# Expert rows written to token order by an indirect store, read back by plain loads, and twelve shared sequences among layer 1's expert tiles

## The edit

The list of layer l now holds, for each slot, the number `k * 4096 + token` (k is 0 or 1, which of the token's two experts it is), and for slots that no token takes a row number of a spare area. From it come the token to gather (`slot_tok`, the low 12 bits) and the row to store to (`slot_row`). GpSimd stores each tile's result with an indirect DMA to that row, seven tiles behind its gathers; SyncE's plain tile stores are gone. The later gathers are replaced by SyncE's plain loads of 256 KB, one for each k and sequence, issued once all tiles concerned are stored. The tables that gave each token its slot (`table_slots`) are left out. Twelve shared sequences, one every six turns from turn 2, go among layer 1's tiles, and four come behind; `finish` of sequences 0 to 7 stands at turns 49 to 70, that of the others among and behind the late ones.

```diff
@@ -34,9 +34,10 @@
 PAD = -NH % AHEAD
 PAD0 = -NJ % AHEAD
 N1 = 2 * NH
-UPS = {20: 0, 38: 1, 46: 2, 51: 3, 56: 4, 61: 5, 66: 6, 71: 7}
+UPS = {2 + 6 * n: n for n in range(12)}
+FINALS = {NH + 10 + 3 * n: n for n in range(NSEQ // 2)}
 EARLY = len(UPS)
-FINALS_AT = NH + 8
+BEHIND = 7
 MH, MP, MS, TAPS = 4, 64, 64, 4
 I0, I1S, I1 = 512, 256, 128
...
@@ -151,9 +152,8 @@
 
 
     end = N1 + 3
-    finals = {FINALS_AT + 5 + 4 * n: n for n in range(EARLY)}
     for t in range(end):
-        yield t, [tile(t - k) for k in range(4)], *(None if n is None else of(n) for n in (UPS.get(t), UPS.get(t - 1), finals.get(t)))
+        yield t, [tile(t - k) for k in range(4)], *(None if n is None else of(n) for n in (UPS.get(t), UPS.get(t - 1), FINALS.get(t)))
...
@@ -206,8 +206,8 @@
 
 
     xn_rows = [nc.dram_tensor(f"xn_rows{l}", (NTOK, D), F32, kind="Internal").ap() for l in range(2)]
-    lists = nc.dram_tensor("lists", (E * NTOK, 1), I32, kind="Internal").ap()
-    y_rows = [nc.dram_tensor(f"y_rows{l}", (n * P, D), F32, kind="Internal").ap() for l, n in enumerate((NJ, NH, NH))]
+    lists = [nc.dram_tensor(f"lists{l}", (E * NTOK, 1), I32, kind="Internal").ap() for l in range(2)]
+    y_rows = [nc.dram_tensor(f"y_rows{g}", (TOPK * NTOK + E * NTOK, D), F32, kind="Internal").ap() for g in range(3)]
...
@@ -409,7 +409,7 @@
             ("sg", 1, "scalar"), ("h", 2, "vector"), ("dn", 2, "tensor"), ("yo", 2, "scalar"))}
         x["wu"], x["u"] = ev(f"expert_wu"), ev(f"expert_u", 1, 1, "tensor")
         x["got"] = [ev(f"expert_got{v}", 0, 16, None, (b + RING - 1 - v) // RING) for v in range(RING)]
-        x["out"] = [ev(f"expert_out{v}", 1, 16, "sync", (b + RING - 1 - v) // RING) for v in range(RING)]
+        x["out"] = [ev(f"expert_out{v}", 0, 16, None, (b + RING - 1 - v) // RING) for v in range(RING)]
         return x
...
@@ -443,7 +443,7 @@
 
     PARTS = [Part(0, 0, 0, NT, NJ, 0, 0, bank[6], 0),
              Part(1, 1, 0, NT // 2, NH, 0, 0, bank[4], 64),
-             Part(2, 1, NT // 2, NT // 2, NH, NH, NH + PAD, bank[3], 0)]
+             Part(2, 1, NT // 2, NT // 2, NH, NH, NH + PAD, bank[5], 0)]
     s_nop = sem("unfused_wait")
...
@@ -568,25 +569,28 @@
                     N[0]["stored"][v].wait(eng, NSEQ // len(XN0) - 1)
             eng.dma_start(wdn0[:, e, :, :], a["dn0"][e].rearrange("(c p) n -> p c n", p=P)).then_inc(s_wdn0, 16)
 
-        def store_xn(l):
-            def body(r):
-                N[l]["xn"].wait(eng, r.n)
-                rows = xn_rows[l].rearrange("(t p) d -> p t d", p=P)
-                N[l]["stored"][r.u].mark(eng.dma_start(rows[:, bass.ds(r.n * CH, CH), :], XN[r.u][:, :, :]))
-            rounds(eng, NSEQ, body)
-
-        def store_y(l, r):
-            EX[l]["yo"].wait(eng, r.n)
-            half = int(l == 1 and r.n >= NH)
-            rows = y_rows[l + half].rearrange("(j p) d -> p j d", p=P)
-            EX[l]["out"][r.v].mark(eng.dma_start(rows[:, bass.ds(r.n - half * NH, 1), :], YO[r.v].unsqueeze(1)))
+        def store_xn1(r):
+            N[1]["xn"].wait(eng, r.n)
+            rows = xn_rows[1].rearrange("(t p) d -> p t d", p=P)
+            N[1]["stored"][r.u].mark(eng.dma_start(rows[:, r.n * CH:(r.n + 1) * CH, :], XN[r.u][:, :, :]))
+
+        def y_of(g, n, k):
+            first = k * NTOK + n * SEQ
+            return y_rows[g][first:first + SEQ, :].rearrange("(c p) d -> p c d", p=P)
+
+        def stored_tiles(l, last):
+
+            for v in range(RING):
+                EX[l]["out"][v].wait(eng, (last - v) // RING)
+
+        def load_y0(r):
+            A["comb"].wait(eng, r.n, 2)
+            for k in range(TOPK):
+                A["y"][r.u][k].mark(eng.dma_start((Y1, Y2)[k][r.u], y_of(0, r.n, k)))
 
         eng.wait_ge(s_scratch, 1)
         eng.dma_start(w_in[:, :, :], a["w_in"].rearrange("(k p) n -> p k n", p=P)).then_inc(s_w_in, 16)
         eng.dma_start(w_out[:, :, :], a["w_out"].rearrange("(k p) n -> p k n", p=P)).then_inc(s_w_out, 16)
-        for j in range(NJ):
-            store_y(0, tile(j, NJ))
-
         EX[0]["wu"].wait(eng, NJ - 1)
         eng.dma_start(w_r1, a["gate1"].rearrange("(k p) n -> p k n", p=P)).then_inc(s_l1a, 16)
         eng.dma_start(w_qkv, a["qkv"].rearrange("(k p) n -> p k n", p=P)).then_inc(s_l1a, 16)
@@ -598,19 +602,30 @@
             eng.dma_start(wgu1[:, e, :, 0:I1], a["wg1"][e].rearrange("(k p) n -> p k n", p=P)).then_inc(s_l1b, 16)
             eng.dma_start(wgu1[:, e, :, I1:2 * I1], a["wu1"][e].rearrange("(k p) n -> p k n", p=P)).then_inc(s_l1b, 16)
         eng.dma_start(wdn1, a["wd1"].rearrange("e p n -> p e n")).then_inc(s_l1b, 16)
-        store_xn(1)
+        stored_tiles(0, NJ - 1)
+        load_y0(of(0))
+        load_y0(of(1))
+        for n in range(NSEQ):
+            store_xn1(of(n))
+            if of(n + 2):
+                load_y0(of(n + 2))
+
+        def load_y1(r):
+            u = r.n % YDEEP
+            if r.n >= YDEEP:
+                FC.wait(eng, r.n, YDEEP)
+            for k in range(TOPK):
+                FY[u].mark(eng.dma_start(YF[u][k], y_of(1 + r.n // (NSEQ // 2), r.n, k)))
 
         def store_out(r):
             FC.wait(eng, r.n)
             FO[r.u].mark(eng.dma_start(x_out[:, bass.ds(r.n * CH, CH), :], X[:, bass.ds(r.n * CH, CH), :]))
-        stored = 0
-        for j in range(N1):
-            store_y(1, tile(j))
-            if j > FINALS_AT + 8 and (j - FINALS_AT) % 4 == 1 and stored < EARLY:
-                store_out(of(stored))
-                stored += 1
-        for n in range(stored, NSEQ):
-            store_out(of(n))
+        for half in range(2):
+            stored_tiles(1, (half + 1) * NH - 1)
+            for n in range(half * NSEQ // 2, (half + 1) * NSEQ // 2):
+                load_y1(of(n))
+            for n in range(half * NSEQ // 2, (half + 1) * NSEQ // 2):
+                store_out(of(n))
         for u in range(2):
             FO[u].wait(eng, NSEQ // 2 - 1)
...
@@ -665,14 +680,14 @@
             g = 0 if l == 0 else 1 + m // (NSEQ // 4)
             for q in range(part * TB * TOPK // parts, (part + 1) * TB * TOPK // parts):
                 k, t = q // TB, m * TB + q % TB
-                eng.indirect_dma_start(lists, bass.IndirectOffsetOnAxis(slot_l[:, k, t:t + 1], 0),
-                                       tok_i[:, t:t + 1], None).then_inc(s_scat[g], 16)
+                eng.indirect_dma_start(lists[l], bass.IndirectOffsetOnAxis(slot_l[:, k, t:t + 1], 0),
+                                       tok_i[:, k, t:t + 1], None).then_inc(s_scat[g], 16)
 
         def fetch_lists(g):
             n = PARTS[g].tiles
             eng.wait_ge(s_scat[g], 16 * PARTS[g].count * TOPK)
             eng.wait_ge(s_lidx, g + 1)
-            eng.indirect_dma_start(list_i[0:n, :], None, lists.rearrange("(b n) o -> b (n o)", n=P),
+            eng.indirect_dma_start(list_i[0:n, :], None, lists[PARTS[g].l].rearrange("(b n) o -> b (n o)", n=P),
                                    bass.IndirectOffsetOnAxis(tx_i[0:n, :], 0)).then_inc(s_list, 16)
...
@@ -718,11 +733,21 @@
             x["got"][j % RING].mark(eng.indirect_dma_start(
                 XG[j % RING], None, xn_rows[l], bass.IndirectOffsetOnAxis(slot_tok[:, j:j + 1], 0)))
 
+        def store_tile(l, j):
+
+            x, g = EX[l], 0 if l == 0 else 1 + j // NH
+            x["yo"].wait(eng, j)
+            x["out"][j % RING].mark(eng.indirect_dma_start(
+                y_rows[g], bass.IndirectOffsetOnAxis(slot_row[:, j:j + 1], 0), YO[j % RING], None))
+
         eng.wait_ge(s_slots, 1)
         for v in range(len(XN0)):
             N[0]["stored"][v].wait(eng, NSEQ // len(XN0) - 1)
-        for j in range(NJ):
-            gather_tile(0, j)
+        for j in range(NJ + BEHIND):
+            if j < NJ:
+                gather_tile(0, j)
+            if j >= BEHIND:
+                store_tile(0, j - BEHIND)
         EX[0]["wu"].wait(eng, NJ - 1)
         for u in range(2):
...
@@ -731,19 +756,6 @@
         eng.memset(NM.rearrange("p c j q -> p (c j q)"), 0.0).then_inc(s_fill, 1)
         eng.wait_ge(s_sp, 4)
         EX[0]["dn"].wait(eng, NJ - 1)
-
-        def fetch_row(r, q):
-            c, k = q // TOPK, q % TOPK
-            t = r.n * CH + c
-            if q == 0:
-                A["comb"].wait(eng, r.n, 2)
-            A["y"][r.u][q].mark(eng.indirect_dma_start(
-                (Y1, Y2)[k][r.u][:, c, :], None, y_rows[0], bass.IndirectOffsetOnAxis(slot_i[k][:, t:t + 1], 0)))
-
-        for v in range(RING):
-            EX[0]["out"][v].wait(eng, (NJ - 1 - v) // RING)
-        for q in range(CH * TOPK):
-            fetch_row(of(0), q)
         pipelined(eng, NSEQ, 2, mamba)
...
@@ -755,15 +767,13 @@
                                         pattern=[[0, 2], [1, P]], channel_multiplier=-1)
             A["sel"][h].mark(ins)
 
-        def attention(fetch, c, a, b, d):
+        def attention(c, a, b, d):
             m, part = ((a.n - 3) // 2, (a.n - 3) % 2) if a and a.n > 2 else (None, 0)
```

(102 more changed lines are left out.)

## The program it belongs to

```python
    x = L0_attn_u
    xn = _layernorm(x, axis=-1)
    x = x + _L0_attn_ref(xn, ...) + _L0_ffn_ref(xn, ...)   # mamba; experts of inner width 512
    xn = _layernorm(x, axis=-1)
    x = x + _L1_attn_ref(xn, ...) + _L1_ffn_ref(xn, ...)    # causal attention, 16 heads; experts of inner width 128
    return x

    # both feed-forward parts: a shared one for every token, and the two best of eight experts
    y = jnp.einsum('te,eth->th', cw, eo)
    shared = jax.nn.silu(xf @ sg) * (xf @ su) @ sd
    return (y + shared).reshape(b, s, h)
```

## Where the time went without the edit

| | us |
|---|---|
| median of three runs | 1488.12 (1485.55 to 1495.28) |
| the profiled execution's own time | 1489.11 |
| its span in the trace | 1487.4 |
| TensorE busy (matmuls) | 1402.7 (94%) |
| VectorE busy | 823.2 (55%) |
| GpSimd busy | 580.6 (39%) |
| ScalarE busy | 517.5 (35%) |
| chain of work that ended last, share on TensorE | 83% |
| gathers of tiles (149 indirect DMAs), GpSimd | 142.1 busy |
| scatters of token numbers (128 indirect DMAs), GpSimd | 125.4 busy |

### One profiled run, no edit

The page is one execution under the profiler, slowest core; times in us unless marked ns, Lnnn a source line. Parts: engine busy times, 40 slices in busy tenths (PEclk is TensorE's granted clock), DMA queues, the critical chain, the costliest instruction groups (busy, mean ns, idle before and its releaser), DMA issues.

```text
span 1487.4 us, 29576 instructions
## 1 busy us (share of the span) xinstructions
PE 1402.7 (94%) x10753; PEld 1132.6 (76%) x10753; DVE 823.2 (55%) x2307; ACT 517.5 (35%) x1099; POOL 580.6 (39%) x762
## 2 busy tenths in 40 slices
PE   7997799999999999899999889999999997999997
PEld 6886688999999999766666556666666664898886
DVE  4554434433343334378888767677777763434545
ACT  2221113222222222233333245555555553554431
POOL 2354422111111111122222436656566445547756
PEclk9999899999999999999999899999999999999999
DMA  5897712111111112230000111111111000444554
GB/s 181 140 106 63 103 25 75 47 51 51 47 47 50 51 44 50 72 103 1 0 0 0 40 40 44 26 41 30 37 30 38 9 9 16 138 136 147 166 149 145
DMA packets 73185, 94.75 MB, mean 64 GB/s; under 512 B 14878, under 2 KB 61368, under 8 KB 73057
## 3 DMA queue, kind: packets, MB, share of 16 engines
q1 hardware_dynamic: 55440, 56.54, 17.2%
q0 software_dynamic: 17616, 36.48, 9.7%
HBM read 60.66 MB, written 32.31 MB: 63 GB/s over the span
## 4 chain that ended last, share of the span: by engine, by line
PE 83%; DVE 6%; DMA 4%; issue 2%; POOL 2%; ACT 1%; another core or an unknown queue 1%; POOLq 0%; DVEq 0%; ACTq 0%
PE score L1634 47%; PE mixed L1634 19%; PE side L1634 11%; DMA xn_rows<-ARENA 3%; PE side L1837 2%; POOL ARENA L783 2%; DVE WGU L1485 2%; PE side L1644 1%; PE mixed L2004 1%; DVE stats L1041 1%; PE side L1997 1%; DVE X L1510 1%; PE side L1783 1%; PE side L1902 0%
## 5 line engine op out<-in xcount | busy, mean ns | idle before, releaser
L718 POOL DMA_INDIRECT XN<-xn_rows,slot_tok x149 | 142.1, 954 | 366.5 <-PE side L1837 341.6
L1634 PE MATMUL score<-xT,HT 128*128 128x128 f32 x1136 | 208.4, 275 | 0.0
L1485 DVE TENSOR_REDUCE WGU<-score 128x2 f32<-128x256 f32 (+1 forms) x256 | 131.0, 554 | 98.5 <-PE score L1634 98.2
L1634 PEld LDWEIGHTS score<-xT,HT 128*128 128x128 f32 x1136 | 166.9, 192 | 0.0
L754 POOL TENSOR_SCALAR_AFFINE_SELECT ARENA<-ARENA 128x256 f32<-128x256 f32 x256 | 104.8, 433 | 137.0 <-ACT ARENA L955 135.3
L955 ACT ACTIVATE ARENA<-score 128x768 f32<-128x768 f32 x128 | 103.8, 811 | 137.3 <-PE score L1634 136.4
L668 POOL DMA_INDIRECT lists<-token_no,w_in x128 | 125.4, 980 | 58.3 <-issue 31.0
L1634 PE MATMUL score<-ARENA 32*128 32x256 f32 (+1 forms) x2048 | 124.6, 348 | 12.8 <-DVE WGU L1485 7.6
L1634 PE MATMUL mixed<-ARENA,HT 128*128 x568 | 134.2, 380 | 0.0
L925 ACT ACTIVATE sh_gu<-mixed 128x256 f32<-128x256 f32 x149 | 57.1, 383 | 218.8 <-PE mixed L1634 218.8
L1284 DVE TENSOR_TENSOR HT<-sh_gu,score 128x128 f32<-128x128 f32 (+1 forms) x149 | 71.2, 478 | 112.0 <-issue 57.5
(11 more groups left out here) (252 smaller groups left out, 2718.0 us busy)
## 6 DMA issues: line engine op xcount, KB each, us to landing
y_rows<-sh_gu SPq DMA_DIRECT2D x149, 128.0 KB
WGU<-in_gu SPq DMA_DIRECT2D x8, 1024.0 KB
xn_rows<-XN SPq DMA_DIRECT2D x24, 256.0 KB
X<-in_u SPq DMA_DIRECT2D x16, 256.0 KB, 5.8
ARENA<-in_dn SPq DMA_DIRECT2D x8, 512.0 KB, 16.3
out<-X SPq DMA_DIRECT2D x16, 256.0 KB, 2.7
XN<-xn_rows,slot_tok POOLq DMA_INDIRECT x149, 2.8
xn_rows<-ARENA SPq DMA_DIRECT2D x8, 256.0 KB
```

Of the source, the lines that this page charges most:

```text
L718: x["got"][j % RING].mark(eng.indirect_dma_start(XG[j % RING], None, xn_rows[l], bass.IndirectOffsetOnAxis(slot_tok[:, j:j + 1], 0)))
L1485: ins = eng.tensor_reduce(o, score[:, 2 * h:2 * h + 2, c * P:(2 * c + 1) * P], AX.X, ALU.max, negate=True)
L1634: return eng.matmul(o, l, r, start=start, stop=stop)
```

## A guess before measuring

It took TensorE and GpSimd as evenly loaded, layer 1's tiles ending near 1455 us, 1462 with 6 us coupling loss; then 19 us sequences, 8 us finishing and 3 us store gave 1491, less attention's 2: 1489 us, between 1471 and 1507.

## Measured

The edit cost 1.1% of the run time.

| | before | after |
|---|---|---|
| median of 13 runs each, us | 1489.76 (1473.39 to 1497.89) | 1504.15 (1498.29 to 1516.5) |
| ratio, 95% interval | | 1.0108 (1.0074 to 1.0142) |
| the profiled execution's own time, us | 1489.11 | 1512.27 |
| its span in the trace, us | 1487.4 | 1509.6 |
| GpSimd busy, us | 580.6 | 606.8 |

The kernel became slower by 1.1%, some 14 to 16 us. Two stretches tell where. Take as the *tile stage* the time from TensorE's first transpose of a gathered tile in layer 1 to the start of the last tile's store, and as the *tail* all that comes after. The first fence is the timeline of the kernel before (start us, us, engine and line, what), the second one's rows are of the changed kernel.

What follows compares the result with a forecast made beforehand.

Steps and rivals of the forecast that it cites:

- four sequences 19 us: Layer 1's tile stage: four shared sequences moved into it add about 19 us of TensorE work, ending the tiles at about 1456.
- the coupling of TensorE and GpSimd: Layer 1's tiles: two evenly loaded engines, coupled by a ring of four, lose about 6 us more, to 1462 us.
- 195 us from GpSimd's first gathers: Layer 1's tiles: 78 gathers and 78 stores, 156 x 1.25 us from before 1265 us, end near 1455 us.
- its 29: Behind the tiles, 1462 to 1491 us: four sequences on TensorE 19 us, six finishing steps 8 us, an output store 3 us.
- the 2 us for attention: Attention stage: four row gathers fewer per sequence on GpSimd gain only 2 us, as TensorE is nearly full there.
- The rival that was named: Layer 1's tiles: GpSimd's pair paces them and stops at inserted sequences, 1510 us; slower by over 1% was given 0.22.
- Its first half: Layer 1's tiles: GpSimd's pair of gather and store, every 2.5 us, really paces the tiles.
- Its second half: Layer 1's tiles: GpSimd stops at each inserted sequence too, about 1 us in six tiles more, 13 us in all.
- The chain of 32 gathers: Behind layer 1's tiles: expert-row gathers every 1.25 us, 1440.3 to 1480.2 us; the change takes these 40 us away.
- the six finishing steps: Tail, on VectorE behind the last four sequences: an estimated 8 us, from 1481 to 1489 us.
- Layer 0's stores: Layer 0's expert tiles: paced by TensorE, so a second indirect DMA for each tile should be hidden.
- 20 to 30: SyncE's 256 KB loads replacing the late gathers: 20 to 30 us for 4 MB, overlapping the late sequences.

## Looking back

### Why the prediction was right in its range and wrong in its centre

The prediction gave 1489 us, next to no change, with a range of 1471 to 1507; measured were 1504.15 us, a ratio of 1.0108 (1.0074 to 1.0142). The range held the time near its upper end, the forecast of no change did not hold. In what follows the *tile stage* is the time from TensorE's first transpose of a tile in layer 1 to the start of the last tile's store, the *tail* all behind it.

**The main cause.** With the tile stores moved to it, GpSimd has to issue two indirect DMAs for each of layer 1's tiles, one every 1.28 us, and 78 pairs at 2.56 us are 200 us. That is longer than TensorE needs for the tiles and twelve shared sequences together, which with GpSimd's stores gone took 190.5 us. The stage grew by 33.3 us and the tail shrank by 17.7, and the difference of 15.6 us is the slowdown. All durations in us, the stretches from one trace each:

| kernel | tile stage | tail | both | ratio to before |
|---|---|---|---|---|
| before | 173.3 | 49.8 | 223.1 | 1 |
| the change | 206.6 | 32.1 | 238.7 | 1.0108 |
| the change, eight shared sequences instead of twelve | 205.2 | 47.1 | 252.3 | 1.0164 |
| before with twelve shared sequences | 193.6 | 50.0 | 243.6 | 1.0134 |
| the change, layer 1's stores by SyncE, loads spread | 190.5 | 33.8 | 224.3 | 1.0016 |
| the change, loads spread only | 201.3 | 31.9 | 233.2 | 1.0085 |

Taking four sequences of TensorE's work out of the stage left it at 205.2 us. Taking the stores off GpSimd, with the loads spread in both, took 10.8 us of the stage away, and the kernel then took 1.0016 (0.9979 to 1.0053) of the time of before, against 1.0085 (1.0045 to 1.0125) with them. The windows of the whole stage show both engines: the change, the change with its loads spread, and that one with SyncE's stores. Columns: window, its length, busy us (and instructions) of TensorE's matmuls, its weight loads, VectorE, ScalarE and GpSimd, granted clock, share of the DMA engines, GB/s.

```profile
1270.90:1477.50 206.60, 193.64 (x1237) 171.82 (x1238) 83.89 (x234) 83.28 (x260) 150.15 (x152) 0.98 0.39 127
1245.12:1446.40 201.28, 190.72 (x1237) 169.56 (x1238) 84.38 (x234) 82.95 (x260) 150.54 (x151) 1.00 0.41 130
1259.36:1449.90 190.54, 186.22 (x1228) 168.60 (x1229) 82.31 (x233) 83.75 (x259) 70.78 (x74) 1.00 0.44 138
```

With 0.30 us behind each instruction GpSimd's own work is 196 us in the first two, so it waited some 11 and 5 us there; in the third it is 93 us.

Step by step the 33.3 us that the stage grew by are 17.2 for four sequences more on TensorE (173.3 to 190.5), 10.8 for GpSimd's stores (to 201.3), and 5.3 to the change, of which nearly 4 stand behind the sixteen loads of 256 KB issued at once and the rest at the stage's start, where that execution's granted clock was lower. The shares depend on the order: with the stores moved first, the stage is at 205.2 us already, and four sequences more add 1.4. What sets the stage is the longer of two engines' work, and not a sum. Whether a deeper ring of tile buffers, or stores that follow their gathers closer than seven tiles, would take the waits away was not tested.

**The step that failed: the size of the loss where two engines are evenly loaded.** The prediction gave four sequences 19 us and the coupling of TensorE and GpSimd "about 6 us more", 25 in all. The four sequences were well sized (17.2 us, or 20.3 on the kernel before). The loss beyond them was 13 to 16 us, not 6. It took the stage for evenly shared, where GpSimd's own work in it was 196 us and TensorE without GpSimd's stores took 190.5, and three terms were too small or missing. It took 1.25 us for an indirect DMA from a row of gathers alone, while a gather and a store in turn came out at 1.28, which over 156 of them is 5 us; the profile of before already had its scatters at 125.4 / 128 = 0.98 us, against 0.94 for those gathers. It counted 195 us from GpSimd's first gathers, but the ring lets only four of them go ahead of TensorE's first tile, so that 152 of the 156 fall into the stage, and there GpSimd waited some 6 us more while the first tiles passed. And the burst of loads was not in the sum at all.

The stage ended up 8.3 us longer than the 25 more that were forecast for it, the tail 3.1 us longer than its 29, and the 2 us for attention do not show: these are most of the 15 us between 1489 and 1504. The sum itself has a slip of 1 us, as 1489 and 3 are 1492, not 1491.

The rival that was named had GpSimd's pair pacing the tiles and stopping at each inserted sequence too, 13 us in all. Its first half is the mechanism that came true. Its second half is not: between 1286 and 1405 us of the changed kernel GpSimd never idles longer than 0.31 us, though sequences are inserted there. So that its 1510 us was nearer than 1489 is in part luck.

**What held.** The chain of 32 gathers, 40 us behind the tiles, is gone, and the tail shrank from 49.8 to 32.1 us; neither part does that alone, as it is 50.0 with the twelve sequences and the gathers kept, and 47.1 with the loads and eight sequences. The prediction had 29 us for it; the six finishing steps behind TensorE's last result were put at 8 us and took 10.3:

```profile
1494.31 0.69 DVE L1208 TENSOR_TENSOR X<-X,side 128x512 f32<-128x512 f32 x1 [0.89 <-PE side L1601]
1496.04 0.69 DVE L1208 TENSOR_TENSOR X<-X,mixed 128x512 f32<-128x512 f32 x1 [1.04 <-PE mixed L1601]
1496.64 10.34 DVE L1560 SCALAR_TENSOR_TENSOR X<-ARENA,cw,X 128x256 f32<-128x256 f32 x24
```

These are VectorE's last rows in the changed kernel: 24 sums in one run, of four each for six sequences.

**What brought nothing.** Attention was to gain 2 us from four gathers less for each sequence. With the old layer 0 and attention layer 1's first tile came at 1245.3 us, with the new ones at 1245.1 and 1244.5 in the same group of runs: the gain doesn't show. Layer 0's stores are hidden behind TensorE as forecast: with them back on SyncE layer 1's first tile came no earlier (1249.7 us), and the ratio was 1.0089 (1.0062 to 1.0116).

**The two parts lean on each other.** The stores and loads alone, with eight shared sequences, cost 1.6% (1.43 to 1.85); the twelve sequences alone, on the kernel before, cost 1.3% (1.02 to 1.66); both together cost 1.1% (0.74 to 1.42). The intervals of the last two overlap, and that of the first begins where the last one's ends. The first makes a stage that is too long for eight sequences, the second fills it; the second leaves a tail in which nothing hides the gathers, the first removes them.

The Trainium skill, Perfetto Trace Analysis, section What "DMA-bound" means, names an issuing engine's track solid with DMA slices as one kind of bound, and says that this window is the making of descriptors and not the moving of data. The trace agrees: GpSimd's slices of 0.97 us stand 0.30 us apart for 119 us on end (1286 to 1405), a tile's gather lands 2.8 us (median) after its issue, and the DMA engines' share is 0.32 until the loads come. The Trainium skill, DMA: Bandwidth & Descriptors, section SWDGE vs HWDGE vs iDMA, gives plain transfers to SyncE or ScalarE and irregular ones to GpSimd; here the stage was 10.8 us shorter with a plain store by SyncE than with the irregular one by GpSimd.

### What to carry to other kernels

Before an indirect DMA is moved to GpSimd, count all of its indirect DMAs of that stage, multiply by the pace of two different ones in turn, and compare with what the bounding engine needs there: here GpSimd's 196 us of issuing beside a TensorE that without it took 190.5 us made a stage of 201 to 207 us, longer than either. A chain that is taken from the tail only pays if its work isn't put, doubled, into the stage ahead of it. And a block of loads that waits for one event goes out as a burst; spread it over the work that doesn't need it yet, above all where the same queue also has stores that free buffers: with SyncE storing the tiles the stage took 200.6 us with the burst and 190.5 with the loads spread.

### What the runs showed of the hardware

- An indirect DMA of 128 rows of 1 KB mostly holds GpSimd 0.94 to 0.98 us with 0.30 us to the next, whether it gathers or scatters; gathers in a row came every 1.25 us, a gather and a store in turn every 1.28 us.
- Plain loads of 256 KB went far faster than the rows of before let one expect (120 to 147 GB/s there, with GpSimd's gathers setting the pace): 332 and 346 GB/s in the windows from 1485 to 1495 us of the changed kernel. At that rate 4 MB are an estimated 12 us, not 20 to 30.
- During the burst of sixteen such loads, from 1380 us on, the gathers landed 6.1 us after their issue (median) instead of 2.8:

```profile
ARENA<-y_rows SPq DMA_DIRECT2D x16, 256.0 KB, 6.6
...
y_rows<-sh_gu,slot_row POOLq DMA_INDIRECT x9, 6.0
XN<-xn_rows,slot_tok POOLq DMA_INDIRECT x8, 6.1
```

These rows are DMA issues of the changed kernel from 1380 to 1400 us: what, count, KB each, median us to landing.
